# A quarter of the shared experts' units taken out of the mixer's steps, and the carried part scaled on ScalarE

## What was changed

- In steps 16 to 64 no unit of the shared experts runs where `i % 4 == 3`: 12 steps without one. Steps 68, 70, 72, 74 and 76 run two units, and the last seven units run beside routed groups 11 to 17, behind the loop.
- The scratch areas that the routed experts share with the tiles that the units still read are carved in another order, and VectorE waits for the units that read each area before it writes there.
- The carried part is scaled on ScalarE, in four activations (one for each head, 128x64), in place of one tensor_tensor on VectorE.

```diff
+    units = {i: 1 for i in range(LAG, LAST + NC) if i > NC or i % 4 != 3}
+    for i in range(NC + 3, min(ROUTED_AT[-1], NC + 13)):
+        if i not in ROUTED_AT:
+            units[i] = 2
+    unit_ends, units_so_far = {}, 0
+    for i in sorted(units):
+        units_so_far = min(units_so_far + units[i], NC + 4)
+        unit_ends[i] = units_so_far
     def shared_units(i):
-        return [i - LAG] if 0 <= i - LAG < NC + 4 else []
+        return range(unit_ends.get(i - 1, unit_ends.get(i - 2, 0)), unit_ends[i]) if i in unit_ends else []
+    def beside_group(gr):
+        return LAST + gr - GROUPS_IN_LOOP
...
         carve, used = carver(xT[:])
-        slots_out = [carve(W) for _ in range(3)]
-        slotsT = [carve(W) for _ in range(3)]
         w1_now = [carve(HB * P) for _ in range(8)]
+        slotsT = [carve(W) for _ in range(3)]
+        slots_out = [carve(W) for _ in range(3)]
...
# TensorE, behind the loop
             for gr in range(GROUPS_IN_LOOP, GROUPS):
+                shared_experts(beside_group(gr))
                 routed_group(gr)
...
# ScalarE, in step i, behind silu(z) and ahead of the scaling of chunk i's inputs
+                c = i - 3
+                if at(i, 3, NC) and c % CPB:
+                    on.wait_ge("y_out", c + 1)
+                    on.wait_ge("chunk_decays", 3 * steps_range(c) + 3)
+                    on.wait_ge("y_sum", kept_upto(c) - 1)
+                    for k in range(NH):
+                        e.activation(y_carried[:, k * HD:(k + 1) * HD], dve_ring.bank("out", c)[:, DI + k * HD:DI + (k + 1) * HD], ACT.Copy,
+                                     scale=into[:, c, k:k + 1]).then_inc(S["y_carried"])
...
# ScalarE, behind the loop
+                hidden_of_shared(beside_group(gr))
                 if gr + 1 < GROUPS:
                     routed_silu(gr + 1)
...
# VectorE, gate_y(c)
                 if c % CPB:
-                    on.wait_ge("chunk_decays", 3 * steps_range(c) + 3)
-                    e.tensor_tensor(heads(y_carried[:]), heads(bank[:, DI:2 * DI]), per_head(into[:, c, :]), ALU.mult).then_inc(S["y_carried"])
-                    yield
-                    on.wait_ge("y_carried", kept_upto(c))
+                    on.wait_ge("y_carried", NH * kept_upto(c))
                     e.tensor_tensor(y_inside[:], bank[:, 0:DI], y_carried[:], ALU.add).then_inc(S["y_sum"])
```

More of the change, by code:

```diff
@@ L32 @@
     "consts_cast", "w_out_scaled", "rate_negated", "dt_raw_added", "dt_step", "conv", "running", "state",
-    "mix", "y_carried", "y_sum", "skip_diag", "gated", "residual", "ln_stats", "shift",
+    "mix", "y_sum", "skip_diag", "gated", "residual", "ln_stats", "shift",
     "logits", "top", "hot", "rows_taken", "shared_added", "w1_scaled", "early_total", "early_table", "table", "slots_turned", "w1_picked",
     "routed_out", "gate", "routed_added", "last_rstd",
-    "rate", "dt_exp", "chunk_decays", "step_decay", "rows_copied", "xbc_raw", "xbc_silu", "z_silu", "xdt", "g_squares", "bt",
+    "rate", "dt_exp", "chunk_decays", "step_decay", "rows_copied", "xbc_raw", "xbc_silu", "z_silu", "y_carried", "xdt", "g_squares", "bt",
     "gT_copied", "x1", "x2", "xn", "xnT_copied", "hidden_silu", "routed_silu", "gate_exp", "second_scaled",
@@ L211, in mamba_moe @@
     for gr in range(GROUPS_IN_LOOP, GROUPS):
+        act_uses += [("hidden", u) for u in shared_units(beside_group(gr)) if u < NC]
         if gr + 2 < GROUPS:
@@ L326, in mamba_moe, with units_of @@
         carve, used = carver(xT[:])
+        def units_of(n):
+            return 4 * -(-(used[0] + n) // W)
+        w1_now = [carve(HB * P) for _ in range(8)]
+        slotsT = [carve(W) for _ in range(3)]
+        SLOTST_UNITS = units_of(0)
+        OUT_UNITS = [units_of((b + 1) * W) for b in range(3)]
         slots_out = [carve(W) for _ in range(3)]
-        slotsT = [carve(W) for _ in range(3)]
-        w1_now = [carve(HB * P) for _ in range(8)]
         gexp = carve(NC * NR).rearrange("p (c r) -> p c r", c=NC)
-        AREA_UNITS = 4 * -(-used[0] // W)
+        GEXP_UNITS = units_of(0)
         carve, _ = carver(raw[:].rearrange("p k i -> p (k i)"))
@@ L746, in routed_group, with shared_experts @@
                 mm.then_inc(S["routed_down"])
+            def shared_experts(i):
+                for u in shared_units(i):
+                    if u >= 4:
+                        t, c4 = divmod(u - 4, 4)
+                        on.wait_ge("hidden_silu", 4 * t + 4)
+                        on.wait_ge("w2_loaded", 16)
+                        on.wait_ge("shared_added", t)
+                        on.wait_ge("dt_raw_added", 3)
+                        for n in range(NSH):
+                            e_no, k = divmod(n, HB)
+                            mm = e.matmul(down_bank[:, c4 * P:(c4 + 1) * P], hid[(4 * t + n) % NHID][:, c4 * P:(c4 + 1) * P], w2_shared[:, e_no, k, :],
+                                          start=(n == 0), stop=(n == NSH - 1))
+                        mm.then_inc(S["down"])
+                    if u < NC:
+                        t, n = divmod(u, 4)
+                        e_no, k = divmod(n, HB)
+                        on.wait_ge("w1_scaled", NE - NR)
+                        on.wait_ge("xnT_copied", t + 1)
+                        bank = act_bank("hidden", u)
+                        e.matmul(bank[:], w1_shared[:, e_no, k * P:(k + 1) * P], xnT[t], start=True, stop=True).then_inc(S["hidden"])
             dt_raws(*STEPS[0])
@@ L778, in tensor_program @@
                     tr.then_inc(S["gT"])
[L779 to L797, removed]
+                shared_experts(i)
                 c = i - 5
@@ L929, in by_token, with hidden_of_shared @@
                     normalise(s - 2, "x2")
+            def hidden_of_shared(i):
+                for u in shared_units(i):
+                    if u < NC:
+                        on.wait_ge("hidden", u + 1)
+                        was = u - NHID
+                        if was >= 0:
+                            on.wait_ge("down", 4 * (was // 4) + 4)
+                        on.wait_ge("dt_step", 3 * DT_CHAIN)
+                        e.activation(hid[u % NHID][:], act_ring.bank("hidden", u)[:], ACT.Silu).then_inc(S["hidden_silu"])
             dt_exp(0)
@@ L978, in scalar_program @@
                     e.activation(gT[c % 2][:].rearrange("p k i -> p (k i)"), act_ring.bank("gT", c)[:, 0:DI], ACT.Copy).then_inc(S["gT_copied"])
[L979 to L987, removed]
+                hidden_of_shared(i)
                 t = due(i, 11)
@@ L1391, in routed_group @@
                     on.wait_ge(f"returned{b}", 64 * (gr // len(slots_out)))
+                on.wait_ge("hidden", OUT_UNITS[b])
                 cols = slice(0, len(slot_tiles(gr)) * P)
@@ L1397, in gates_before @@
                 best = top_v[:, :, 0:1]
+                on.wait_ge("hidden", GEXP_UNITS)
                 e.tensor_tensor(rms_of[:], rstd[:, :, 0, :], rstd[:, :, 1, :], ALU.mult).then_inc(S["gate"])
@@ L1470, in by_token, with shared_add @@
                             ln_shift(u, 1, 3 * NT + 2 * n + 2)
+            def shared_add(i):
+                for u in shared_units(i):
+                    if u >= 4 and u % 4 == 3:
+                        t = (u - 4) // 4
+                        on.wait_ge("down", 4 * t + 4)
+                        on.wait_ge("x1", 4 * t + 4)
+                        e.tensor_tensor(x[:, 4 * t:4 * t + 4, :], down_bank[:].rearrange("p (c d) -> p c d", c=4), x[:, 4 * t:4 * t + 4, :], ALU.add).then_inc(S["shared_added"])
             later = steps_of(0)
@@ L1520, in vector_program @@
                     ln_shift(t, 2, 3 * t + 3)
[L1521 to L1526, removed]
+                shared_add(i)
                 if i == NC + 2:
@@ L1533, in vector_program @@
                 if n == 1:
-                    on.wait_ge("hidden", AREA_UNITS)
+                    on.wait_ge("hidden", SLOTST_UNITS)
                     for gr in range(2):
@@ L1544, in vector_program @@
                     gates_before()
+                shared_add(beside_group(gr))
                 routed_group(gr)
```

## The program it belongs to

```python
zxbcdt = jnp.einsum('bld,df->blf', x, in_proj_w)
z, xBC, dt = jnp.split(zxbcdt, [256, 768], axis=-1)
xBC = silu(causal_conv4(xBC) + conv_b)
x_part, B, C = jnp.split(xBC, [256, 384], axis=-1)        # 4 heads of 64
dt = softplus(dt + dt_bias)
state = state * exp(A * dt_t) + (x_t * dt_t) (x) B_t;  y_t = state . C_t
y = y + x_part * D
g = rmsnorm(y * silu(z)) * norm_w
x = layernorm(x + g @ out_proj_w)

gates = softmax(x @ router_w)                             # 14 routed experts
top_v, top_i = top_k(gates, 2)                            # renormalised over the two
routed = sum over the 2 chosen of gate * ffn_e(x)         # ffn: silu(rms(x) @ W1) @ W2, hidden 256
shared = ffn_14(x) + ffn_15(x)                            # 2 shared experts, all tokens
x = layernorm(x + routed + shared)
```

## Baseline

| what | value |
|---|---|
| time, median of 3 runs | 737.63 us (736.3 to 738.86) |
| the profiled execution, its own time | 740.43 us |
| its span | 738.6 us |
| TensorE (PE) busy, share of the span | 628.8 us, 85% |
| VectorE (DVE) busy | 606.4 us, 82% |
| ScalarE (ACT) busy | 445.8 us, 60% |
| GpSimd (POOL) busy | 497.5 us, 67% |

### One profiled run, no edit

One profiled execution on the slowest core, in us unless ns is written; L12 is line 12 of the kernel. 1 busy time (PEld: TensorE's weight loads), 2 busy tenths in 40 slices (PEclk: granted clock), 3 DMA queues, 4 the chain that ended last, 5 costly groups with the idle time before them and its releaser, 6 DMA issues.

```text
span 738.6 us, 14780 instructions
## 1 busy us (share of the span) xinstructions
PE 628.8 (85%) x4299; PEld 534.1 (72%) x4299; DVE 606.4 (82%) x1817; ACT 445.8 (60%) x1225; POOL 497.5 (67%) x547
## 2 busy tenths in 40 slices
PE   5987778999999999999999999799996877777610
PEld 4766667778778778777878888688896877767610
DVE  4899979999999999999999998665834634589976
ACT  4885587687777777786786775345221422345637
POOL 2144445678778778777788788747777777777742
PEclk9999999999999999999999999989998999999755
DMA  8631011112112211121121110632343333566427
GB/s 318 201 129 43 31 46 44 53 50 64 62 47 66 56 57 61 49 65 52 54 69 45 60 55 23 238 107 70 102 107 93 96 107 100 167 202 172 152 59 261
DMA packets 62639, 70.76 MB, mean 96 GB/s; under 512 B 10335, under 2 KB 45285, under 8 KB 62304
## 3 DMA queue, kind: packets, MB, share of 16 engines
q1 hardware_dynamic: 52656, 52.79, 23.6%
q0 software_dynamic: 8608, 16.87, 6.7%
q10 hardware_dynamic: 1296, 0.16, 0.1%
HBM read 48.55 MB, written 23.01 MB: 97 GB/s over the span
## 4 chain that ended last, share of the span: by engine, by line
PE 39%; DVE 16%; issue 16%; ACT 13%; POOL 12%; DMA 3%; SPq 1%; POOLq 0%; DVEq 0%; ACTq 0%
POOL returned L597 10%; PE bank L855 5%; PE bank L797 5%; PE bank L788 4%; DVE xbcT_area L1112 4%; ACT x L904 4%; PE bank L771 3%; PE bank L852 3%; PE bank L842 3%; ACT rows L996 2%; DVE decay_area L1120 2%; PE bank L804 2%; PE bank L756 2%; PE bank L859 2%; POOL dispatched L656 2%
## 5 line engine op out<-in xcount | busy, mean ns | idle before, releaser
L597 POOL DMA_INDIRECT returned<-xT,slots_in x141 | 143.0, 1014 | 47.5 <-issue 43.8
L656 POOL DMA_INDIRECT dispatched<-rows,row_u x128 | 148.2, 1158 | 31.6 <-issue 31.6
L1112 DVE SCALAR_TENSOR_TENSOR xbcT_area<-raw,conv_w,xbcT_area 128x512 f32<-128x512 f32 x162 | 127.1, 785 | 2.5 <-ACT xbcT_area L970 2.5
L915 ACT ACTIVATE raw<-bank 128x512 f32<-128x512 f32 (+1 forms) x71 | 41.1, 590 | 89.8 <-PE bank L723 89.2
L941 ACT ACTIVATE zs<-bank 128x256 f32<-128x256 f32 x64 | 24.3, 380 | 111.4 <-PE bank L756 111.3
L1120 DVE TENSOR_TENSOR_SCAN decay_area<-decay_area,ident_heads 128x512 f32<-128x512 f32 x64 | 87.3, 1364 | 0.0
L723 PE MATMUL bank<-xT 128*128 128x128 f32 x564 | 74.8, 289 | 14.3 <-DVE xT L1382 14.0
L723 PEld LDWEIGHTS bank<-xT 128*128 128x128 f32 x564 | 70.5, 203 | 16.3 <-DVE xT L1382 14.0
L1393 DVE COPY xT<-bank 128x512 f32<-128x512 f32 (+1 forms) x36 | 24.4, 677 | 68.6 <-DMA returned<-xT,slots_in 54.0
L644 POOL TENSOR_TENSOR state_kept<-state,whole 128x256 f32<-128x256 f32 x56 | 45.7, 816 | 39.7 <-DVE state L1138 25.9
L743 PE MATMUL bank<-xbcT_area,raw 128*128 x564 | 72.4, 284 | 0.0
(11 more groups left out here) (233 smaller groups left out, 1514.3 us busy)
## 6 DMA issues: line engine op xcount, KB each, us to landing
decay_area<-decay_rows SPq DMA_DIRECT2D x64, 256.0 KB, 3.2
slots_in<-dispatched SPq DMA_DIRECT2D x141, 64.5 KB
hid<-returned SPq DMA_DIRECT2D x18, 256.0 KB, 3.6
xT<-xT_dram SPq DMA_DIRECT2D x8, 512.0 KB, 8.0
x<-x_dram SPq DMA_DIRECT2D x8, 512.0 KB, 7.6
out_dram<-x SPq DMA_DIRECT2D x16, 256.0 KB, 4.3
xT<-returned SPq DMA_DIRECT2D x14, 256.0 KB
returned<-xT,slots_in POOLq DMA_INDIRECT x141
```

What stands on the lines that cost most here:

```text
L597: e.indirect_dma_start(returned, bass.IndirectOffsetOnAxis(ap=slots_in[sb_][:, n, D:ROW].bitcast(U32), axis=0), slots_out[b][:, n * P:(n + ...
L656: e.indirect_dma_start(dispatched, bass.IndirectOffsetOnAxis(ap=row_u[t % 2][:, m:m + 1], axis=0), rows[t % 3][:, k, c4, :], None).then_in ...
L1112: e.scalar_tensor_tensor(o, r[:, n:n + W], conv_w[:, k, TAPS - 1 - n:TAPS - n], o, ALU.mult, ALU.add).then_inc(S["conv"])
```

## Timing with the edit

New time over old: 1.0434, so slower.

The changed kernel takes 769.38 us (median of 8 runs, 768.03 to 770.85), against 737.12 us before (8 runs): a ratio of 1.0434, with a 95% interval of 1.0415 to 1.0454. It is 32 us slower.

What follows compares the result with a forecast made beforehand. The prediction took TensorE, VectorE and ScalarE together to bound the mixer, and GpSimd's indirect writes the routed part. From 737.6 us it took 17 us of mixer gain and added 11 us for later units: 732 us, range 723 to 742.

Steps and rivals of the forecast that it cites:

- a nearly even three-way balance: Mixer step after the change: TensorE about 6.1 us, VectorE 6.1, ScalarE 6.0, from 6.6, 6.5 and 5.2.
- the gain of 17 us: Mixer: 0.35 us of a possible 0.6 for some 45 steps, and a little for the first steps.
- The price of the product on ScalarE: Mixer step: four small activations add 0.9 us to ScalarE, by the alike row 48.1/52.
- VectorE's saving: Mixer step: VectorE loses the carried product, 19.6/49 = 0.4 us.
- the handing over from ScalarE to VectorE: Mixer: full engines wait on each other and the carried part crosses engines, so 0.35 us of 0.6 counted.
- The units left out of the mixer give 0.5 us a step.: Mixer: 12 of 48 shared-expert units, 2.1 us of TensorE each, go; TensorE saves 0.5 us a step.
- The units made up later stick out by 11 us.: Routed part: of 25 us of TensorE work about 10 us stick out, plus 1 us for uneven filling.
- The 15 us of room: Routed part, 500 to 620 us: estimated room on TensorE for the 12 units' 25 us.
- The strongest way to the other side: Mixer: ScalarE delivers late, a step gains only 0.1 us, moved units delay routed groups 11 us: 743 us; slower 0.26.

## Review

### Why the prediction was wrong

The forecast was 732 us, faster; the measured time is 769.4 us, 32 us slower. **The main cause is the carried product on ScalarE: with it put back on VectorE, and all else of the change kept, the kernel takes 736.4 us, 33 us less.** And of ScalarE's load it is mostly the part that falls into two of the mixer's four kinds of step. Four activations of the same size, with nobody waiting for them, cost 1 us when they ran only in the two steps in which ScalarE otherwise waits for TensorE (32 chunks), and 18 us when they ran only in the two through which it works without a pause (24 chunks). They stood a little later in ScalarE's queue than the real product, behind its copy of B out of a PSUM bank. At the real product's place the first two steps aren't free: with the product on ScalarE in those alone, and on VectorE elsewhere, the kernel took 749.6 us, 13 us more than with all of it on VectorE.

A period of the mixer is four steps (four chunks make a tile). TensorE's clock fell in some periods and not in others; "at the full clock" is said of the periods with a granted clock of 1.00, by ten periods of each profile.

1. *"That leaves about 6.1, 6.1 and 6.0 us: a nearly even three-way balance."* This step failed, and with it the gain of 17 us. It divided each engine's busy time by the number of chunks. ScalarE's work is not spread like that: once in four steps it also makes a tile's rows, 3.9 us in one piece, and in the kernel before it worked without a pause from that step into the next, while it waited 1.8 to 3.1 us for TensorE at the start of each of the three others. Work added to the crowded pair (the step with the rows and the next) lengthens it. That the idle time of the other pair can't be borrowed fits the waits on the ring of three PSUM banks that ScalarE empties: with the activations that nobody waits for at the product's place, TensorE waited 26.6 us between 100 and 460 us for ScalarE's copy of B, and 1.9 us without them. In the changed kernel the crowded pair went from 14.6 to 15.9 us, the other from 13.7 to 14.2 us. At the full clock the two pairs took 15.4 and 14.1 us, against 14.1 and 13.6 us with the product back on VectorE: three quarters of the 1.7 us a period lie in the crowded pair. The Trainium skill, page "Perfetto Trace Analysis", section "Optimizing Scalar/DVE Operations", says that with VectorE saturated, offloading some work to ScalarE may make sense. VectorE was at 96.32 of 100 us and ScalarE at 76.54, and the move alone, with the units where they were, took the kernel from 736.6 to 762.1 us: here the measurement decides against it.

2. *The price of the product on ScalarE*, 0.9 us a chunk by the alike activations, was right: 41.5/45 = 0.92 us. So was VectorE's saving. A correct price, summed on an average, gave the wrong sign.

3. *That the handing over from ScalarE to VectorE would cost part of the gain* was seen, and it is not what turned the sign. VectorE waited 46.4 us for the product between 100 and 460 us. Still, the cost is largely there without it: with the activations that nobody waits for in the product's place the kernel took 760.9 us, 24.5 of the 33 us. They took 1.05 us a chunk, the product 0.92, so this overstates the load somewhat. The other 8.5 us hold the handing over and a lower clock, which no run separates. By the traces the clock has a good share: it fell in five of the changed kernel's ten periods, at about 1.0 us each, and in none with those activations. At the full clock the changed kernel's period was even the shorter (29.4 against 29.8 us), so what the handing over costs by itself stays open.

4. *The units left out of the mixer give 0.5 us a step.* With the product on VectorE the period fell from 28.2 to 27.7 us: a unit of 2.1 us was taken out and 0.5 came back, 0.12 us a step, in the main because TensorE then waited mostly 1.1 to 1.3 us in that step for VectorE's mix (19.2 us in 13 waits between 100 and 460 us, against 4.0 us in 3 before). The mixer ended 4 us earlier, not 17, in the one profile of each, and the medians are equal (736.4 and 736.6 us). VectorE, at 96.32 of 100 us, was nearly as full as TensorE, and this half of the change took nothing from it. With the product on ScalarE the same units left out cost 7.3 us (769.4 against 762.1 us with the units back): the wait for the mix came to 1.5 to 2.3 us, and in half of the periods the clock dropped behind it. At the full clock leaving the units out gained 0.4 us a period there too (29.4 against 29.8 us); the drops took it back, above all in the mixer's last period (28.1 us at a clock of 0.88 against 25.3 us at 1.00).

5. *The units made up later stick out by 11 us.* They didn't: from the mixer's end to the kernel's end it is 268.5 us before and 269.1 us after, with 25 us more of TensorE's work in it, and 268.2 us with the product on ScalarE and no unit made up later. TensorE went to 39.8 of 40 us (540 to 620 us), and GpSimd's writes kept their pace. The 15 us of room was read only up to 620 us; the room behind it (TensorE busy 29.5 of 40 us from 620 to 660 us) was left out.

6. *The strongest way to the other side* named the right engine and queue, and gave 743 us: it let the mixer's gain shrink to 0.1 us a step, and charged 11 us for the units made up later, which cost nothing that shows. It did not let the gain turn into a loss of 0.45 us a step (30.0 against 28.2 us in four).

### What to carry to other kernels

Before moving work to an engine that is idle by a quarter, look at its timeline over one whole period of the loop, and add the work at its place there: a queue that is full through two steps of four has no slack to give in those, whatever its average. See also which buffer releases stand behind the new work in that queue; here its place alone, ahead of silu(z) where ScalarE waits for TensorE anyhow, was worth 19 us (750.8 against 769.4 us). And leaving work out of an engine that meets its partner in every step buys only what the partner leaves over, 0.5 us of 2.1 here.

### What the runs showed of the hardware

TensorE's granted clock fell to 0.50 in the middle of a dense stretch, behind one wait of 1.98 us, and eight matmuls that take 1.06 us at the full clock took 1.92 us. Between 100 and 460 us the mean clock was 0.99 before and 0.96 after. A period with such a drop was about 1.0 us longer (30.5 against 29.4 us), which comes on top of the wait itself. The same wait in another period was not followed by a drop, so the rows of one period can't foretell it. Kernels with such waits are best compared by the periods in which the clock stayed at 1.00.

The product's four activations of 128x64 overlap: 319 ns each by the mean, 0.92 us for four and not 1.28.
